# Keys and queries of the last three quads in seven half-size block products

**Profiler page.** How to read it: one execution, slowest core, us unless ns; L and a number is a source line. 1 busy time by engine, 2 the same in 40 slices (tenths; PEclk the granted TensorE clock), 3 DMA queues, 4 the chain that set the end, 5 groups by cost and what they waited for, 6 DMA issues and landing times.

```text
span 385.6 us, 7470 instructions; the slowest of 8 cores (382.9 to 385.6 us)
## 1 busy us (share of the span) xinstructions
PE 376.0 (98%) x2438; PEld 316.1 (82%) x2438; DVE 254.8 (66%) x937; ACT 213.6 (55%) x699; POOL 178.9 (46%) x175
## 2 busy tenths in 40 slices
PE   7999999999999999999999999999999999999993
PEld 6788888988888888888888898888888888888783
DVE  3665850677923869508599777891499529839984
ACT  2377962693334962329963269233494339628653
POOL 2423594145645438654208637564058404513761
PEclk9999999999999999999999999999999999999997
DMA  6699282028866084697523674355728571853784
GB/s 162 187 302 278 50 213 80 3 55 163 255 183 219 2 219 119 173 232 243 124 95 79 188 205 137 86 149 155 205 49 223 166 220 29 216 168 109 181 259 164
DMA packets 54231, 61.20 MB, mean 159 GB/s; under 512 B 6528, under 2 KB 38016, under 8 KB 54144
## 3 DMA queue, kind: packets, MB, share of 16 engines
q1 hardware_dynamic: 49872, 58.36, 55.2%
q10 hardware_dynamic: 4320, 2.36, 2.4%
HBM read 27.93 MB, written 15.73 MB: 113 GB/s over the span
## 4 chain that ended last, share of the span: by engine, by line
PE 93%; DMA 4%; DVE 1%; ACT 0%; SPq 0%; issue 0%
PE ring L528 40%; PE ring L537 34%; PE ring L564 8%; PE ring L575 7%; PE ring L518 3%; DMA x_raw<-x_first 2%; DMA prob<-w_q 1%; DMA prob<-w_k 1%; PE ring L585 1%; ACT w_hi_q L733 0%; DVE last_stats L1000 0%; DVE x_raw L998 0%; SPq L329 0%; DVE norm L982 0%; DVE x_raw L976 0%
## 5 line engine op out<-in xcount | busy, mean ns | idle before, releaser
L1154 POOL TENSOR_TENSOR prob<-prob,inv_sum 128x512 f32<-128x512 f32 x64 | 66.9, 1071 | 104.1 <-DVE inv_sum L921 104.1
L913 DVE CUSTOM_DVE_ANT_0 prob<-ring,mask 128x128 f32<-128x128 f32 x256 | 55.3, 285 | 83.8 <-PE ring L564 83.8
L764 ACT ACTIVATE prob<-prob,neg_max 128x128 f32<-128x128 f32 x256 | 99.3, 403 | 11.6 <-DVE neg_max L913 11.6
L744 ACT ACTIVATE k_full<-ring,bk_col 128x512 f32<-128x512 f32 x32 | 37.4, 1220 | 62.2 <-PE ring L528 53.7
L764 ACT ACTIVATION_READ_ACCUMULATOR prob<-prob,neg_max 128x1 f32 x256 | 51.9, 203 | 0.0
L537 PE MATMUL ring<-w_hi_v,xt_hi 128*128 128x512 f32 x128 | 51.0, 399 | 0.0
L750 ACT ACTIVATE q_full<-ring,bq_col 128x512 f32<-128x512 f32 x32 | 21.9, 689 | 51.9 <-PE ring L528 50.7
L537 PE MATMUL ring<-w_lo_v,xt_hi 128*128 128x512 f32 x128 | 49.9, 390 | 0.0
L537 PE MATMUL ring<-w_hi_v,xt_lo 128*128 128x512 f32 x128 | 49.9, 390 | 0.0
L1139 POOL TENSOR_TENSOR xt_lo<-x_raw,xt_hi 128x512 fp32r<-128x512 f32 x28 | 39.2, 1421 | 13.9 <-DVE xt_hi L891 13.9
L528 PE MATMUL ring<-xt_hi,w_hi_k 128*128 128x512 f32 x112 | 43.7, 390 | 0.0
(11 more groups left out here) (95 smaller groups left out, 713.4 us busy)
## 6 DMA issues: line engine op xcount, KB each, us to landing
prob_t<-turned_early SPq DMA_DIRECT2D x64, 128.0 KB, 2.7
prob_t<-prob SPq DMA_DIRECT2D x64, 128.0 KB, 2.7
x_raw<-x_feat SPq DMA_DIRECT2D x28, 256.0 KB, 6.4
x_res<-x_tok SPq DMA_DIRECT2D x28, 256.0 KB, 5.0
x_feat<-x_turned SPq DMA_DIRECT2D x64, 64.0 KB, 2.1
x_tok<-x_res SPq DMA_DIRECT2D x16, 256.0 KB, 2.3
out<-x_res SPq DMA_DIRECT2D x12, 256.0 KB, 3.2
att_lo<-x_turned SPq DMA_DIRECT2D x24, 64.0 KB, 2.1
```

The costliest lines, as they stand in the source:

```text
L744: act.activation(key_columns(m), key_bank_view(s, m), ACT.Identity, bias=bk_col[layer_of(s)][:, m:m + 1]).then_inc(k_set, 1)
L764: last = act.activation(prob[b][:, i, n, :], prob[b][:, i, n, :], ACT.Exp, bias=neg_max[b][:, i, n:n + 1], scale=-1.0, accum_out=row_sum[b ...
L913: last = dve.tensor_tensor_reduce(prob[b][:, i, n, :], score_bank(b, i)[:, n, :], mask[layer][:], -SCALE, BIG, ALU.add, ALU.min, neg_max[b ...
L1154: pool.tensor_tensor(prob[b][:, i], prob[b][:, i], inv_sum[b][:, i, :].unsqueeze(2).to_broadcast([P, NC, NODES]), ALU.mult).then_inc(norm_ ...
```

**Starting point.**

| | value |
|---|---|
| median of 3 executions | 388.58 us (388.5 to 389.07) |
| profiled execution | 387.35 us, span 385.6 us |
| PE (TensorE) busy | 376.0 us, 98% |
| DVE (VectorE) busy | 254.8 us, 66% |
| ACT (ScalarE) busy | 213.6 us, 55% |
| POOL (GpSimd) busy | 178.9 us, 46% |
| chain that ended last | PE 93%, DMA 4%, DVE 1% |

**Reference program.**

```python
def layer(x, adj, Wq, bq, Wk, bk, Wv, bv):          # Wo, bo in layer 1 only
    q = (x @ Wq + bq).reshape(b, n, 8, 64)           # x: [128, 128, 512], W: [512, 512]
    k = (x @ Wk + bk).reshape(b, n, 8, 64)
    v = (x @ Wv + bv).reshape(b, n, 8, 64)
    scores = einsum('bqhd,bkhd->bhqk', q, k) / 8
    attn = softmax(scores masked by adj)
    out = einsum('bhqk,bkhd->bqhd', attn, v).reshape(b, n, 512)
    return out @ Wo + bo                             # layer 2 returns out
x = layernorm(x + layer(x, ...))                     # layer 1
x = layernorm(x + layer(x, ...))                     # layer 2
```

**Change tried.** In steps 5, 6 and 7 the keys and the queries are each a product of two 2 by 2 block matrices (256 contracted features by 256 output features, and 256 contracted features by 256 tokens), made in Winograd's form of Strassen's scheme: seven block products of 12 matmuls of 256 columns each for keys, and seven for queries. The four sums of weight blocks are made once, in steps 4 and 5: VectorE sums those of the keys and POOL those of the queries in `k_full` and `q_full`, ScalarE takes the high parts, VectorE and POOL the low parts. The raw weights are read from HBM once more for that. In each of steps 4 to 6 VectorE makes four sums of input blocks in `x_raw`, ScalarE their high parts and POOL their low parts. The products are gathered in PSUM in an order in which a bank holds a partial sum that ScalarE takes out between two products (`part_out`), and VectorE adds the rest to it in SBUF (`total_...`). The order of some work on VectorE, POOL and ScalarE is changed to fit. Lines left out declare semaphores, repeat the four-line helpers or move a transfer to another queue.

```diff
@@ -70,7 +70,10 @@
...
-        x_raw = [sb(f"x_raw{b}", [P, D]) for b in range(QB)]
+        x_raw_all = sb("x_raw", [P, QB, D])
+        x_raw = [x_raw_all[:, b, :] for b in range(QB)]
+        xs_hi = sb("xs_hi", [P, 4, 2, T // 2], F32R)
+        xs_lo = sb("xs_lo", [P, 4, 2, T // 2], F32R)
         q_full = sb("q_full", [P, NC, T])
         k_full = sb("k_full", [P, NC, T])
@@ -131,6 +134,23 @@
...
+            return t[:, 2 * k:2 * k + 2, n * T // 2:(n + 1) * T // 2]
+        def in_blocks(t):
+            return [t[:, i, :].rearrange("p (c n) -> p c n", c=2) for i in range(NC)]
+        full = {"k": k_full, "q": q_full}
+        ws_raw = {n: [quarter(full[n], *at) for at in ((0, 0), (1, 1), (0, 1), (1, 0))] for n in ("k", "q")}
+        o_hi, o_lo, spare = in_blocks(w_hi["o"]), in_blocks(w_lo["o"]), in_blocks(att_hi)
+        ws_hi = {"k": o_hi[0:3] + [quarter(w_hi["k"], 0, 1)], "q": [o_hi[3], spare[0], spare[1], quarter(w_hi["q"], 0, 1)]}
+        ws_lo = {"k": o_lo[0:3] + [quarter(w_lo["k"], 0, 1)], "q": [o_lo[3], spare[2], spare[3], quarter(w_lo["q"], 0, 1)]}
+        Y_BANK = {"k": 4, "q": 5}
+        X_BANK = {"k": 7, "q": 6}
+        Z_BANK = {"k": 0, "q": 1}
         k_in = [sem(f"k_in{u}") for u in range(NC)]
         k_hi_set = sem("k_hi_set")
@@ -201,6 +233,12 @@
         FIRST_LAYER = QB * G
+        SEVEN = G + 1
+        def by_seven(s):
+            return SEVEN <= s <= LAST
@@ -277,6 +315,25 @@
         def raw_of(b):
             return x_raw[b]
+        def raw_quarter(i, k):
+            return (x_raw_all[:, 2 * i:2 * i + 2, :].rearrange("p b m -> p (b m)")
+                    .rearrange("p (r k m) -> p r k m", k=2, m=2 * SQ)[:, :, k, :])
+        def sum_of(j):
+            return raw_quarter(*[(1, 1), (0, 0), (1, 0), (0, 1)][j])
+        def projected(n, i, j, m):
+            t = full[n][:, 2 * j + m, i * T // 2:(i + 1) * T // 2]
+            return t.rearrange("p (b j n) -> p b n j", b=2, n=SQ) if n == "k" else t
+        def part_bank(n, bank, m):
+            t = ring[bank][:, m * T // 2:(m + 1) * T // 2]
+            return t.rearrange("p (b n j) -> p b n j", b=2, j=BLK) if n == "k" else t
         def res_of(a, b):
@@ -343,13 +400,15 @@
                 sp.wait_ge(x_lo_set, QB * (s - 1) + b + 1)
+                if by_seven(s - 1):
+                    sp.wait_ge(xs_lo_set, 4 * (s - SEVEN))
                 sp.dma_start(raw_of(b)[:], src).then_inc(raw_in[b], 16)
             def load_res(a, b):
                 if a == LAST:
                     sp.wait_ge(x_lo_set, QB * (LAST + 1))
+                    sp.wait_ge(xs_lo_set, 4 * (LAST + 1 - SEVEN))
                 elif a > G:
                     sp.wait_ge(y_out[b], 16 * (a - G))
                 elif a > 0:
@@ -421,6 +480,10 @@
                     store_y(sp, LAST, QB - 1)
                     return
+                if s == G:
+                    sp.wait_ge(score_done, QB * (G + 1))
+                    for n in ("k", "q"):
+                        sp.dma_start(full[n][:], wts[n + "1"].rearrange("(c p) n -> p c n", p=P)).then_inc(ws_in[n], 16)
                 if s + 2 <= LAST:
                     for b in range(QB):
                         load_raw(s + 2, b, layer_of(s + 2))
@@ -429,6 +492,9 @@
                     carry_attention(sp, a, 1)
                 turn_probs(s, 0)
                 turn_probs(s, 1)
+                if s == LAST - 1:
+                    carry_attention(sp, a, 2)
+                    carry_attention(sp, a, 3)
@@ -544,6 +610,102 @@
             def queries(s, m):
                 feature_unit(m, "q", s % 2, m, q_done)
+            def part(bank, ws, xs, first=False, last=False):
+                for m in range(2):
+                    cols = slice(m * P, (m + 1) * P)
+                    for c in range(2):
+                        parts = [(ws[0], xs[0]), (ws[0], xs[1]), (ws[1], xs[0])]
+                        for n, (wp, xp) in enumerate(parts):
+                            done = pe.matmul(ring[bank][:, m * T // 2:(m + 1) * T // 2], wp[:, c, cols], xp[:, c, :],
+                                             start=(first and m == 0 and c == 0 and n == 0), stop=last,
+                                             skip_group_check=True)
+                return done
+            def keys_and_queries(s):
+                z, a, par = s - SEVEN, s - 1, s % 2
+                def w(n, k, h):
+                    return quarter(w_hi[n], k, h), quarter(w_lo[n], k, h)
+                def w_sum(n, j):
+                    return ws_hi[n][j], ws_lo[n][j]
+                def x(i, k):
+                    return quarter(xt_hi[par], k, i), quarter(xt_lo[par], k, i)
+                def x_sum(j):
+                    return xs_hi[:, j], xs_lo[:, j]
+                def bank_free(m):
+                    if layer_of(s - 2) == 0:
+                        pe.wait_ge(sum_set, QB * (s - 2) + m + 1)
+                    else:
+                        pe.wait_ge(at1_blocks_set, QB * (s - 2 - G) + m + 1)
+                if s < LAST:
+                    pe.wait_ge(masked_set, 2 * QB * s)
+                    pe.wait_ge(v_set, QB * a + 2)
+                else:
+                    pe.wait_ge(masked_set, 2 * QB * s - 3)
+                part(Y_BANK["k"], w("k", 0, 0), x(0, 0), first=True).then_inc(part_done["k"], 1)
+                if s < LAST:
+                    pe.wait_ge(v_set, QB * a + 3)
+                else:
+                    pe.wait_ge(masked_set, 2 * QB * s - 2)
+                part(Y_BANK["q"], w("q", 0, 0), x(0, 0), first=True).then_inc(part_done["q"], 1)
+                pe.wait_ge(masked_set, 2 * QB * s)
+                part(X_BANK["k"], w("k", 1, 0), x(0, 1), first=True, last=True).then_inc(part_done["k"], 1)
+                if s < LAST:
+                    pe.wait_ge(v_set, QB * a + 4)
+                part(X_BANK["q"], w("q", 1, 0), x(0, 1), first=True, last=True).then_inc(part_done["q"], 1)
+                bank_free(0)
+                pe.wait_ge(xs_lo_set, 4 * z + 1)
+                pe.wait_ge(ws1_lo_set, 1)
+                part(Z_BANK["k"], w_sum("k", 0), x_sum(0), first=True)
+                bank_free(1)
+                pe.wait_ge(ws1_lo_set, 2)
+                part(Z_BANK["q"], w_sum("q", 0), x_sum(0), first=True)
+                pe.wait_ge(xs_lo_set, 4 * z + 3)
+                pe.wait_ge(ws_lo_set, 3)
+                pe.wait_ge(part_set["k"], 4 * z + 1)
+                part(Y_BANK["k"], w_sum("k", 1), x_sum(1)).then_inc(part_done["k"], 1)
+                pe.wait_ge(ws_lo_set, 4)
+                pe.wait_ge(part_set["q"], 4 * z + 1)
+                part(Y_BANK["q"], w_sum("q", 1), x_sum(1)).then_inc(part_done["q"], 1)
+                pe.wait_ge(ws_lo_set, 5)
+                pe.wait_ge(part_set["k"], 4 * z + 2)
+                part(Y_BANK["k"], w_sum("k", 2), x_sum(2)).then_inc(part_done["k"], 1)
+                pe.wait_ge(ws_lo_set, 6)
+                pe.wait_ge(part_set["q"], 4 * z + 2)
+                part(Y_BANK["q"], w_sum("q", 2), x_sum(2)).then_inc(part_done["q"], 1)
+                pe.wait_ge(part_set["k"], 4 * z + 3)
+                part(Y_BANK["k"], w_sum("k", 3), x(1, 1), last=True).then_inc(part_done["k"], 1)
+                pe.wait_ge(part_set["q"], 4 * z + 3)
+                part(Y_BANK["q"], w_sum("q", 3), x(1, 1), last=True).then_inc(part_done["q"], 1)
+                pe.wait_ge(xs_lo_set, 4 * z + 4)
+                pe.wait_ge(total_set["k"], 3 * z + 2)
+                part(Z_BANK["k"], w("k", 1, 1), x_sum(3), last=True).then_inc(part_done["k"], 1)
+                pe.wait_ge(total_set["q"], 3 * z + 2)
+                part(Z_BANK["q"], w("q", 1, 1), x_sum(3), last=True).then_inc(part_done["q"], 1)
+            def projected_whole(s):
+                z = s - SEVEN
+                for n in ("k", "q"):
+                    pe.wait_ge(part_set[n], 4 * z + 4)
+                    pe.wait_ge(total_set[n], 3 * z + 3)
+                if layer_of(s - 2) == 0:
+                    pe.wait_ge(sum_set, QB * (s - 2) + QB)
+                else:
+                    pe.wait_ge(at1_blocks_set, QB * (s - 2 - G) + QB)
@@ -614,7 +776,10 @@
                 if first:
                     first_keys()
                     first_queries()
-                for m in range(0 if first else NC):
+                if by_seven(s):
+                    keys_and_queries(s)
+                plain = not first and not by_seven(s)
+                for m in range(NC if plain else 0):
@@ -636,10 +801,13 @@
                     pe.wait_ge(w_lo_set, 4 if first else 12)
-                pe.wait_ge(k_set, NC * (s + 1))
-                values(s, 0)
-                pe.wait_ge(q_set, NC * (s + 1))
+                if by_seven(s):
+                    values(s, 0)
+                    projected_whole(s)
+                else:
+                    pe.wait_ge(k_set, NC * (s + 1))
+                    values(s, 0)
+                    pe.wait_ge(q_set, NC * (s + 1))
                 scores(s, 0)
```

(197 more changed lines are left out.)

2 lines of the change are left out of this document (added).

**Forecast.** The prediction took TensorE to bound the kernel where the change acts. Savings of 8.2 us in three steps less 5.7 us of losses left some 2.5 us, giving 386.2 us, with a range of 382.5 to 391.5 us.

**Outcome.** The edit cost 4.0% of the run time.

The changed kernel took 403.06 us as the median of 4 executions (402.66 to 403.85), against 388.58 us of the kernel before beside it (388.50 to 389.07 in 3 executions). The two medians are 3.7% apart, and the ratio is put at 1.0401, with a 95% interval of 1.0366 to 1.0436. A span runs from the first to the last instruction of a core. The kernel before had a median span of 384.1 us over the eight cores of its profile, and the changed kernel 399.65 us over the cores of four executions (396.3 to 402.0).

A forecast was written before the change was run, and what follows sets the result against it.

The forecast's parts named there:

- What bounds the kernel: Where the change acts, TensorE bounds: waits run through it without a gap, keys and queries taking 21.76 us a step.
- The saving of the products: TensorE in steps 5 to 7: 256-column matmuls at 0.113 us save 2.7 us a step, 8.2 us in three.
- The waits at evictions: TensorE waiting while ScalarE takes out key half-tiles between products: 0.3 us allowed twice per step.
- The additions and input sums in steps 6 and 7: VectorE gains some 7.5 us per step, with over 11 idle; last products wait 0.5 to 1 us.
- Step 5: Weight sums add 14 us on POOL, about 4 on VectorE; additions about 3 us late; step loses about 1 us.
- The strongest rival: Half the columns cost over half: at 0.14 us a matmul, about 396 us; chance of slower by over 0.2%: 0.25.

**Why the prediction was wrong.**

The prediction was 386.2 us, 2.4 us faster, within 382.5 to 391.5 us, and the kernel took 403.06 us, 4% slower. The main cause is that the work added to VectorE and POOL made the additions that complete the keys and queries late, so that TensorE, which had never waited there, waited for them: 6.6 us in step 5 and 2.8 us in step 6, each followed by matmuls at 1.2 in place of 2.4 GHz. With these additions alone left out, the median span of a core (first to last instruction) fell from 399.65 to 390.25 us, where the kernel before had 384.1: they are most of the loss and not all of it. In step 5 the delay comes from the sums of the weights: with all weight work left out this step took 23.3 us in place of 35.1 and the median span was 387.95 us.

**What bounds the kernel** was read rightly for the kernel before: TensorE, without a gap. It was no longer so with the change, where the chain lies on TensorE for only 45% of the span.

**The saving of the products** was forecast as 2.7 us a step, by taking half the columns as half the time, 0.113 us. This step failed in size: a matmul of 256 columns takes 0.120 us, so the 168 take 20.2 us and not 19.0. With everything but TensorE's matmuls and ScalarE's evictions left out, a step took 23.3 us against 24.6 before: 1.3 us a step, 3.9 in all, half of the 8.2 forecast. And of the 3.9 us only 0.65 showed in the median span, mostly because the stage after the first score of step 7 grew by 2.4 us. There VectorE waited for attention weights whose transfer stood, in SyncE's queue, behind the transfers of attention of two graphs (5.0 us) that the change had moved there; the forecast has no term for them, and what they cost was not separated by a run.

**The waits at evictions** were forecast as 0.3 us twice a step. The same kernel shows 23.3 us for 20.2 of products and 2.7 of values, so 0.4 us in all. This held. In step 5 TensorE also waited 0.7 us for an eviction, but that one had waited for POOL's last low part of the weight sums.

**The additions and input sums in steps 6 and 7** were priced at 7.5 us of VectorE and a wait of 0.5 to 1 us, as over 11 us had been idle there. Step 7 came near: waits of 0.41 and 0.55 us. Step 6 did not: the four conversions of the input, two of which the change had moved ahead of the layer norm, took 4.7 us there, and TensorE waited 2.84 us and then lost 1.4 us to the clock. An addition of 128 by 256 took 0.60 us for keys and 0.42 for queries where 0.4 had been taken for both. The idle time was counted over the whole step and not up to the point where the last product needs the sums, and it was over 11 us only in step 5 (12.4): in the kernel before, VectorE was idle for 10.8 us of step 6 and 7.1 of step 7. The sum had a slip too: 2.7 us less 0.6 for the evictions and 0.5 to 1 for the additions leaves 1.1 to 1.6 us a step, not 1.5 to 2. With the additions left out step 6 took 23.3 us in place of 27.7.

**Step 5** was the step that failed most. The forecast had the right pieces, 14 us more on POOL (15 measured), VectorE behind it and its additions about 3 us late, and made of them a loss of 1 us; the loss was 10.5 us. VectorE's own share of the weight work was priced at 4 us and took 8.8: three of its four sums took 1.4 to 1.7 us beside POOL, where the first took 0.66, and its two low parts 1.7 to 1.8 us each, for the first of which TensorE waited 2.1 us. The delay was followed through VectorE's wait for the attention weights only, and not through POOL's queue: there the inverse deviations stand behind six low parts, the splitting of the input and two additions of a bias, and VectorE needs them before its additions. With POOL's share of the weight work left out this step took 28.1 us, with VectorE's share left out 32.9 us, and then VectorE waited 11.0 us at a stretch for POOL. The lateness is not a matter of the place of the additions: put ahead of the layer norm of two graphs they moved the wait to the scores, 8.1 us there, and the median span became 402.15 us.

**Step 4** was not in the forecast. ScalarE makes the high parts of the input sums before it takes out the values that the last scores need, and 1.7 us were lost. Of all the kernels run only the one without input sums had the old 26.6 us in this stage; as more was left out of it, the input sums are read as the cause and not isolated.

**The strongest rival** in the prediction was a matmul of 256 columns that takes far more than half, 0.14 us or 0.22 as on the engine at the start. It did not hold: in a steady stream such a matmul took 0.120 us, and 0.21 us came only after long waits. The time ended on that side for another reason, which the prediction had named only as small terms. The rival's own price, about 396 us, was also too low by its terms: 5.3 us lost in the products and 5.7 us of other costs make 399.6 us.

**What to carry to other kernels.**

A saving on the bounding engine is at most what the others can still deliver in time. When work moves to them, list for each new wait of the bounding engine everything that stands before its releaser in that engine's queue, and go on into the queue of each engine that this one waits for: here leaving out 15 us on POOL gave back 7.0 us of the step and leaving out 8.8 us on VectorE 2.2 us, as two short instructions that VectorE needs stood behind POOL's work. Look at a queue of transfers in the same way when others are moved into it. Waits of 2.8 and 6.6 us of TensorE brought a low clock with them, so price that too, and when a block is halved, take the time of the half from a row and not from the whole.

**What the runs showed of the hardware that was not expected.**

**A fixed part per matmul.** 512 columns took 0.227 us and 256 took 0.120 us at a granted clock of 1.00. These matmuls are fp32r, each with new weights of 128 by 128. The difference, 0.107 us, is 256 columns at 2.4 GHz, so 0.013 us of each matmul do not shrink; for the 168 matmuls of a step that is 1.1 us more than halving gives. The Trainium skill, page "TensorE: Matmul & The Clock Gate", section "Wait — 56ns, not 53.3ns?", has such a fixed cost with about 2.5 ns; the interval measured here leaves 13 ns, and here the measurement decides.

**The clock fell after some waits of 2.2 us and more, not after all, and not always at once.** After 6.6 us of waiting TensorE went on at 0.213 us a matmul, with a granted clock of 0.50. After 2.84 us in step 6 four matmuls still came at 0.12 us before the rest came at 0.21; after 2.14 us in step 5 the clock stayed up. In the kernel without POOL's weight work a wait of 2.84 us was followed by 26 matmuls at 0.21 us, and of five waits of 2.2 to 2.4 us before the last key product two were followed by 14 and 15 such matmuls and three by none. So the length of the wait alone does not tell here whether the clock falls. By the same page of the Trainium skill, section "What's actually happening", the clock has two states, 1.2 and 2.4 GHz, set by how busy the engine has been recently. On the cores measured here the trace agrees: the granted clock was 0.50 or 1.00, and in a steady stream 256 columns took 0.213 or 0.120 us.

**VectorE is slowed by POOL in some operations only.** A sum of 128 by 512 with both inputs in SBUF took 0.66 to 0.69 us on VectorE with POOL idle and 1.4 to 1.8 us when it began beside a POOL instruction: 0.69 at 281.01 and 1.66 at 281.74, when POOL's subtractions had begun at 281.12. The additions with one input in PSUM changed little: a pair for keys took 1.20 us beside the same subtractions and 1.07 us with POOL idle. The Trainium skill, page "SBUF — State Buffer", section "Who interferes with whom", says that a VectorE instruction with two SBUF inputs contends with a GpSimd instruction that reads SBUF, and that the one that comes second blocks. The trace agrees. So POOL's work cost VectorE twice, by what it waits for and by the length of its own sums.
